# Q products one step ahead of the k products, activation transposes and halves moved up, in a fused attention and expert kernel

**Profile.** One profiled execution on the slowest core, in us unless ns is written; L12 is line 12 of the kernel. 1 busy time (PEld: TensorE's weight loads), 2 busy tenths in 40 slices (PEclk: granted clock), 3 DMA queues, 4 the chain that ended last, 5 costly groups with the idle time before them and its releaser, 6 DMA issues.

```text
span 1230.0 us, 31126 instructions
## 1 busy us (share of the span) xinstructions
PE 1002.7 (82%) x10109; PEld 868.7 (71%) x10110; DVE 661.9 (54%) x1475; ACT 643.9 (52%) x1505; POOL 295.2 (24%) x440
## 2 busy tenths in 40 slices
PE   3777767776777776773199999999999998999997
PEld 2666556665566665652189999899999897888886
DVE  4777777777777777764343323333233333445554
ACT  3766556556565655651065554555554554545442
POOL 4223333333333333324000000000000000454443
PEclk9878787778878778765599999999999999999999
DMA  3323222222222222211521111111111111343333
GB/s 121 96 95 98 88 94 84 78 81 85 94 85 85 74 84 94 76 37 61 172 71 43 51 51 51 51 42 43 51 51 51 43 43 55 101 125 115 112 119 95
DMA packets 84093, 96.75 MB, mean 79 GB/s; under 512 B 9417, under 2 KB 77649, under 8 KB 84049
## 3 DMA queue, kind: packets, MB, share of 16 engines
q1 hardware_dynamic: 73296, 75.01, 19.3%
q0 software_dynamic: 6144, 16.79, 4.2%
q10 hardware_dynamic: 4608, 4.37, 1.2%
HBM read 60.74 MB, written 35.39 MB: 78 GB/s over the span
## 4 chain that ended last, share of the span: by engine, by line
PE 41%; DMA 4%; DVE 3%; issue 1%; SPq 1%; ACT 1%; ACTq 1%; POOL 0%; DVEq 0%; POOLq 0%
PE ps L82 13%; PE ps L84 13%; PE ps L83 13%; DMA xg<-xnt_dram 2%; PE ps L1140 1%; DMA out<-og 1%; DMA b_sb<-in_b 1%; DVE og L1104 0%; SPq L903 0%; DVE cg L1101 0%; DVE cg L1096 0%; ACTq L945 0%; SPq L888 0%; ACT a L987 0%; ACT a_h L993 0%
## 5 line engine op out<-in xcount | busy, mean ns | idle before, releaser
L964 ACT ACTIVATE a<-ps,b_sb 128x256 f32<-128x256 f32 x312 | 130.3, 472 | 159.1 <-PE ps L84 156.5
L399 ACT ACTIVATE p<-ps,mx 128x128 f32<-128x128 f32 x512 | 145.6, 371 | 88.7 <-DVE mx L490 88.7
L82 PE MATMUL ps<-xbt_h,w_h 128*128 128x256 f16 x624 | 170.9, 274 | 4.1 <-DVE xbt_l L1056 4.1
L84 PE MATMUL ps<-xbt_h,w_l 128*128 128x256 f16 x624 | 170.8, 274 | 0.0
L83 PE MATMUL ps<-xbt_l,w_h 128*128 128x256 f16 x624 | 170.8, 274 | 0.0
L82 PE MATMUL ps<-w_h,a_h 128*128 x624 | 170.1, 273 | 0.1
L84 PE MATMUL ps<-w_h,a_l 128*128 x624 | 170.1, 273 | 0.0
L83 PE MATMUL ps<-w_l,a_h 128*128 x624 | 170.1, 273 | 0.0
L645 PE MATMUL ps<-vals_h,pt_h 128*128 128x17 f16 x512 | 55.0, 179 | 111.8 <-DVE pt_l L494 111.7
L645 PEld LDWEIGHTS ps<-vals_h,pt_h 128*128 128x128 f16 x512 | 44.6, 102 | 135.7 <-DVE pt_l L494 112.6
L1056 DVE TENSOR_TENSOR xbt_l<-ps,xbt_h 128x512 f16<-128x512 f32 x39 | 27.0, 692 | 207.9 <-ACT xbt_h L969 207.9
(11 more groups left out here) (193 smaller groups left out, 2884.3 us busy)
## 6 DMA issues: line engine op xcount, KB each, us to landing
stage<-in_w SPq DMA_DIRECT2D x32, 512.0 KB
xb<-xdisp SPq DMA_DIRECT2D x39, 256.0 KB, 2.6
ydisp<-og SPq DMA_DIRECT2D x39, 256.0 KB, 2.2
xs<-in_x SPq DMA_DIRECT2D x32, 128.0 KB, 2.1
cs<-in_ctx SPq DMA_DIRECT2D x32, 128.0 KB, 2.1
xr<-in_x SPq DMA_DIRECT2D x32, 128.0 KB, 2.1
x_dram<-x SPq DMA_DIRECT2D x32, 128.0 KB, 1.9
xnt_dram<-xnt SPq DMA_DIRECT2D x32, 128.0 KB, 1.7
```

Of the source, the lines that this page charges most:

```text
L82: eng.matmul(out, stationary[0], moving[0], start=start, stop=False)
L84: return eng.matmul(out, stationary[1], moving[0], start=False, stop=stop)
L399: ins = act.activation(p[:, n, :], ps[:, g, i * P:(i + 1) * P], ACT.Exp, bias=mx[par][:, n:n + 1])
L964: ins = act.activation(a32[:, f * R:(f + 1) * R], h_ps(f), ACT.Silu, scale=1 / WSCALE, bias=b1_sb[:, bass.ds(own_e * FB + f, 1)])
```

**Starting point.**

| Measure | Before |
|---|---:|
| Median of 3 runs | 1231.83 us |
| Profiled execution, its own time | 1231.74 us |
| Span of the profile | 1230.0 us |
| Mean granted TensorE clock | 0.884 |
| PE (TensorE matmul) busy | 1002.7 us, 82% |
| DVE (VectorE) busy | 661.9 us, 54% |
| ACT (ScalarE) busy | 643.9 us, 52% |

**Computes.**

```python
def proj(x, w, b):
    y = x @ w.T + b
    return y.reshape(B, -1, HEAD_NUM, D_K).transpose(0, 2, 1, 3)
q = proj(query, w_q, b_q)          # query = layernorm(x)
k = proj(key, w_k, b_k)            # key = value = ctx
v = proj(value, w_v, b_v)
scores = jnp.einsum('bhqd,bhkd->bhqk', q, k) / jnp.sqrt(jnp.float32(D_K))
attn = jax.nn.softmax(scores, axis=-1)
out = jnp.einsum('bhqk,bhkd->bhqd', attn, v)
...
x = x + jnp.tanh(g_xattn[0]) * (out @ w_o.T + b_o)
x = x + jnp.tanh(g_ffn[0]) * ffn(layernorm(x))
```

**Change tried.** On TensorE the two q products (14 matmuls) of group t + 2 are issued at the end of step t, behind the transposes of `on`; the k products stay where both were. The input transposes of group t + 2 move ahead of `attend(t, 0)`. ScalarE makes the high half of those inputs ahead of `expo(t, 3)`, and VectorE the low half ahead of `turned(t, 1)`. The number and the shapes of the instructions in a step stay the same.

```diff
--- before.py
+++ after.py
@@ -450,14 +450,14 @@
                     act.activation(pexp[:], lr[:], ACT.Exp, bias=lmax[:],
                                    accum_out=v["sum_all"][:, bass.ds(b, 1)]).then_inc(rexp_ready, 1)
 
+                b = t + 2
+                if live(b, NB):
+                    act.wait_ge(acts_mm, b + 1)
+                    wait(act, v_mm, b - 1)
+                    act.activation(acts[par][0][:], turn_ps, ACT.Copy).then_inc(acts_hi, 1)
                 if live(t, NB):
                     expo(t, par, 3)
                     turned(t, 2)
-                b = t + 2
-                if live(b, NB):
-                    act.wait_ge(acts_mm, b + 1)
-                    wait(act, v_mm, b - 1)
-                    act.activation(acts[par][0][:], turn_ps, ACT.Copy).then_inc(acts_hi, 1)
             steps(act, FIRST, LO, HI, LAST, step)
 
         @block.vector
@@ -595,6 +595,10 @@
                     wait_apart(dve, spare, ln2_self, b + 1)
                     dve.bn_aggr(mv2[par][:], st2[par][:]).then_inc(ln2_stats, 1)
 
+                b = t + 2
+                if live(b, NB):
+                    dve.wait_ge(acts_hi, b + 1)
+                    dve.tensor_tensor(acts[par][1][:], turn_ps, acts[par][0][:], ALU.subtract).then_inc(acts_ready, 1)
                 if live(t, NB):
                     turned(t, 1)
                 if routes:
@@ -604,10 +608,6 @@
                     wait_apart(dve, spare, route_self, 4 * r + 1)
                     dve.max_index(topi[:], top[:], pexp[:]).then_inc(route_self, 1)
                     dve.tensor_copy(v["gate_all"][:, bass.ds(r * TOPK, TOPK)], top[:, 0:TOPK])
-                b = t + 2
-                if live(b, NB):
-                    dve.wait_ge(acts_hi, b + 1)
-                    dve.tensor_tensor(acts[par][1][:], turn_ps, acts[par][0][:], ALU.subtract).then_inc(acts_ready, 1)
                 if live(t + 1, NB):
                     maxima(t + 1, op, 0)
                 if routes:
@@ -646,6 +646,15 @@
                     pe.matmul(av_ps[:, h, 0:DH], pt[g][0][:, i, :], vals[par][1][:, h, :], start=False, stop=False)
                     ins = pe.matmul(av_ps[:, h, :], pt[g][1][:, i, :], vals[par][0][:, h, :], start=False, stop=True)
                 ins.then_inc(av_mm, 1)
+
+            def project(b, par, n, w):
+                pe.wait_ge(acts_ready, b + 1)
+                for d in range(KB):
+                    cols = slice(d * P, (d + 1) * P)
+                    for k in range(KB):
+                        three(pe, qk_ps[:, n + d, :], parts(wa, w, k, cols), parts(acts[par], n + k), k == 0, False)
+                    ins = pe.matmul(qk_ps[:, n + d, :], bias[:, w, cols], ones[:], start=False, stop=True)
+                return ins
 
             def score(b, pair, par):
                 if pair[0] == 0:
@@ -675,18 +684,9 @@
                 if live(t - 1, NB):
                     turn(t - 1, 3)
                     attend(t - 1, 2, o)
-                if isinstance(t, int) and t == FIRST + 1:
-                    pe.wait_ge(attn_w_ready, 1)
                 b = t + 1
                 if live(b, NB):
-                    pe.wait_ge(acts_ready, b + 1)
-                    for n, w in ((0, WQ), (KB, WK)):
-                        for d in range(KB):
-                            cols = slice(d * P, (d + 1) * P)
-                            for k in range(KB):
-                                three(pe, qk_ps[:, n + d, :], parts(wa, w, k, cols), parts(acts[o], n + k), k == 0, False)
-                            ins = pe.matmul(qk_ps[:, n + d, :], bias[:, w, cols], ones[:], start=False, stop=True)
-                    ins.then_inc(qk_mm, 1)
+                    project(b, o, KB, WK).then_inc(qk_mm, 1)
                 b = t - 3
                 if live(b, NB):
                     pe.wait_ge(xn2_ready, b + 1)
@@ -718,7 +718,6 @@
 
                 if live(t, NB):
                     turn(t, 1)
-                    attend(t, 0, par)
                 b = t + 2
                 if live(b, NB):
                     pe.wait_ge(xn_ready, b + 1)
@@ -729,6 +728,8 @@
                     for k in range(KB):
                         ins = pe.transpose(turn_ps[:, KB + k, :], cs[par][:, k * P:(k + 1) * P], ident[:])
                     ins.then_inc(acts_mm, 1)
+                if live(t, NB):
+                    attend(t, 0, par)
                 b = t - 2
                 if live(b, NB):
                     pe.wait_ge(ot_ready, b + 1)
@@ -749,6 +750,11 @@
                     for k in range(KB):
                         ins = pe.transpose(ot_ps[:, k, :], on[:, k * P:(k + 1) * P], ident[:])
                     ins.then_inc(ot_mm, 1)
+                if isinstance(t, int) and t == FIRST:
+                    pe.wait_ge(attn_w_ready, 1)
+                b = t + 2
+                if live(b, NB):
+                    project(b, par, 0, WQ)
             steps(pe, FIRST, LO, HI, LAST, step)
```

More of the change, by code:

```diff
@@ L451, in step @@
                                    accum_out=v["sum_all"][:, bass.ds(b, 1)]).then_inc(rexp_ready, 1)
-                if live(t, NB):
-                    expo(t, par, 3)
-                    turned(t, 2)
                 b = t + 2
@@ L460, in step @@
                     act.activation(acts[par][0][:], turn_ps, ACT.Copy).then_inc(acts_hi, 1)
+                if live(t, NB):
+                    expo(t, par, 3)
+                    turned(t, 2)
             steps(act, FIRST, LO, HI, LAST, step)
```

**Outcome.** The edit cost 0.91% of the run time.

The changed kernel took 1243.16 us, the median of six runs (1238.0 to 1248.63), against 1231.43 us for the kernel before in six (1229.6 to 1236.01). The ratio is 1.0091, with a 95% interval of 1.0056 to 1.0125: slower by 11.7 us. The profiled execution of the changed kernel is its slowest, 1248.63 us, so sizes read from its trace are somewhat large for the median.

The account below looks back on a forecast made before the run. No engine was taken as full; a chain between PE and VectorE ends each attention step. Terms of -0.15, -0.5 and +0.6 us a step came to about level; about 5 us from the clock gave 1227 us, range 1212 to 1241.

Parts of the forecast that it names:

- this low half costs 0.6 us a step: In the attention, VectorE's low half of the inputs, moved ahead of what the scores wait for, costs 0.6 us every step.
- the input transposes leave the path to the output product: In the attention on PE, moving them ahead of the value product saves 1.0 us in one step of two, 0.5 a step.
- the q block: In the attention, the q products move into PE's 1.17 us idle behind the last score: 0 to 0.3 us a step gained.
- The step that turned the forecast: In the attention, PE's gaps partly filled raise the granted clock a little from 0.79 to 0.81, with steps nearer the short one.
- The three terms: Per attention step: q products -0.15 us, input transposes -0.5, low half of the inputs +0.6; together about level.
- the gain of 5 us: From the clock: all 16 long attention steps losing a quarter of their 1.28 us excess, 0.3 us each.
- The strongest way to the other side: Attention: slow clock on the q products, later work 0.4 us late, low half's 0.6 us unrecovered: 1241 us; slower given 0.28.

**Why the prediction was wrong.**

The prediction was a small gain, to 1227 us. The kernel became slower by 11.7 us, to 1243.16.

The main cause is one moved instruction: VectorE's low half of the next inputs (0.66 to 0.68 us), put ahead of the low half of p that the value product and the scores wait for. With that instruction alone put back where it was, and all the rest of the change kept, the kernel took 1220.37 us, 22.8 us less than the changed one. The kernel before with both halves moved ahead and nothing else took 1250.76 us, 18.0 us more than the unchanged one beside it (1232.74), and with only ScalarE's high half moved 1232.24 us, no difference. Before, the instruction ran while TensorE made the scores, in a wait that VectorE had anyway; now the wait stands empty (59.0 us idle ahead of the maxima, where it was 17.1) and the work is on the path.

- That this low half costs 0.6 us a step was right as the direct part: VectorE starts the half of p 0.58 us later after the residual sum (1.72 against 1.14 us), 18.6 us over 32 steps. Undoing it gave 22.8 us.
- That the input transposes leave the path to the output product, for 0.5 us a step, came near in number, and partly by luck: the stretch up to the residual sum lost 0.41 us, but it lost 0.44 us as well with both halves moved and the transposes left in place. The price was read in a long step, as 1.08 us of transposes in a wait of 2.37 us, and put down to what stands ahead of the output product. The same chain, from the transposes to the residual sum, takes 2.88 us there and 1.44 us in the short step: what makes it long is the clock, 0.50 on that stretch against 1.00. At a clock of 1.00 the move shortened the stretch from 0.89 or 1.31 us to 0.86 or 1.12. As a gain in the time it failed too: the kernel before with the transposes alone moved took 1229.24 us, a gain of 3.9 us and not of the 16 us that 0.5 us a step would be, since the scores' stretch became 0.49 us longer at the lower clock.
- That the q block is worth 0 to 0.3 us a step, 0.15 in the sum: the stretch that it left is 0.24 us shorter. Moved alone it gave nothing (1232.28 us, ratio 0.9995). The 5 us of that term didn't come.
- The step that turned the forecast was the clock. The three terms summed to about level, and the gain of 5 us rested on a granted clock "a little higher", with PE's gaps partly filled. It fell, from 0.80 to 0.76 in the middle of the attention. In the kernel before the stretch from the half of p past the scores to the next maxima took 1.96 or 1.97 us in every one of 23 steps: the low clock never fell on it, but on the way to the output product. In the changed kernel it still takes 1.99 or 2.00 us where the clock on it is 1.00, but 2.65 or 2.66 us at 0.50, and averages 2.35, so 0.38 us a step or 12 us, about what the time lost. The changes of the other stretches sum to -0.07 us a step, which is level, as the three terms were; but part of that is the low clock leaving the output product's stretch, so the prediction came to level in part from the wrong cause.
- The strongest way to the other side was put down as 1241 us, about 2 us from the result, but by the low clock falling on the q block and delaying what follows it. With the q products put back in their old place the kernel still took 1238.22 us, about half of the loss. The low clock did move, but onto the scores. So the number was near, and only the half of it that names the low half on the path was borne out.

How both statements go together: undone alone, the low half gives back more than the whole loss, because the rest of the change is a gain without it (1220.37 us against 1232.74). Against the kernel before, that gain was spent and 11.7 us more. How the lower clock on the scores divides among the moves isn't settled. On the kernel before, both halves ahead brought 0.30 us of it and the high half alone nothing, so the low half can bring it; but the transposes alone brought 0.49 us, and putting the low half back in the changed kernel shortened the scores' stretch by only 0.16 us, and left it 0.22 us over that of the kernel before. Why the clock falls where it does in each order stays open as well. Nor is it settled why the transposes, the q block and the high half gain 12 us together and only 3.9, 0 and 0 us one by one.

The Trainium skill, page "TensorE: Matmul & The Clock Gate", section "What's actually happening", says that "the default state is throttled, and activity releases the throttle". The trace agrees by large stretches: in the experts' part, where PE is nine tenths busy, the clock is 0.99 to 1.00, and in the middle of the attention, where it is some seven tenths busy, 0.76 to 0.80. For a single wait these runs show no rule. In the kernel with the transposes alone moved TensorE idled 1.47 us and the clock then went from 1.00 to 0.50 (1.2 GHz); in the kernel before it idled 1.46 us at the same place and in the changed kernel in one step 2.32 us, and the clock stayed at 1.00 (2.4 GHz).

**What to carry to other kernels.**

Before an instruction moves ahead on an in-order engine, look at both ends: what waits for the one that it is put in front of, and whether it was filling a wait where it stood. Work that lies in the shadow of another engine's work is free, and moving it ahead costs its whole length when nothing that waits for it was late. Before a wait is priced, look at the granted clock of its stretch: here the same chain of matmuls took 1.44 us in one step and 2.88 us in the next. Gains from several moves in a loop that passes between engines should be tested one by one and together, since here they didn't add up.

The Trainium skill, page "TensorE: Matmul & The Clock Gate", section "Architectural detail: the array is 16× 32×32, not 1× 128×128", gives the queues of ScalarE and VectorE as strictly first in, first out. The trace agrees: in the changed kernel's timeline ScalarE had made the high half of p for this quarter from 321.98 us on, in 0.60 us, but VectorE's low half of it, which the scores wait for, starts only at 327.15 us, 0.58 us after the low half of the inputs that was put ahead of it at 326.57.

**What the runs showed of the hardware.**

The granted clock of TensorE follows the kernel's own rhythm, and an order that wins time in one stretch can move the slow level onto another. Two score matmuls together last 0.27 us at the high level and 0.42 us at the low one, and six such pairs in a row stand on the path while VectorE waits. The kernel before had a fixed pattern, steps of 16.51 us and mostly 17.8 us in turn, with the low level never on these scores but on the way to the output product (leg of 2.05 to 2.53 us at 0.50, in 10 of 22 steps); the changed one has steps from 16.32 to 18.72 us, and the spread of its runs is 10.6 us against 6.4. The two steps of the changed kernel shown above, with equal work, differ by 1.85 us at a clock of 0.90 and of 0.70.
